# Last stage, VectorE's program: two blocks of normalization work moved ahead of the gating of the attention output

## The edit

Two blocks of VectorE's list in a step move forward; no instruction is added or taken away, and the waits are the same. The statistics of the experts' sums (two instructions) move from behind the rotated queries to straight behind the sums. The scaling of tile s-6 with gamma and beta and its statistics (four instructions) move from behind the statistics of the recurrence's output to between the state and the gated output `y`.

```diff
                     e.scalar_tensor_tensor(d["ym"][:], YG[1][i % 4][:], weight[:, 1, t:t + 1], d["ym"][:], ALU.mult,
                                            ALU.add).then_inc(S["y1"], 1)
+                for i in tile(s, 1, NT):
+                    e.wait_ge(S["y1"], i + 1)
+                    norm_stats(e, S, "0", i, B[i % 2]["ln0"], B[i % 2]["ym"][:], 3)
                 for i in tile(s, 5, NT):
                     st = B[i % 2]["state"]
...
                     o.then_inc(S["st"], 1)
+                for i in tile(s, 6, NT):
+                    d, n = B[i % 2], B[i % 2]["ln1"]
+                    e.scalar_tensor_tensor(d["yn"][:], d["y"][:], n.mv[:, 0:1], gamma[:], ALU.subtract,
+                                           ALU.mult).then_inc(S["ga"], 1)
+                    e.wait_ge(S["ga"], i + 1)
+                    e.wait_ge(S["rs1"], 2 * i + 2)
+                    if i >= 2:
+                        e.wait_ge(S["ap2"], i - 1)
+                    e.scalar_tensor_tensor(d["yb"][:], d["yn"][:], n.rs[:], beta[:], ALU.mult,
+                                           ALU.add).then_inc(S["ap1"], 1)
+                    e.wait_ge(S["ap1"], i + 1)
+                    norm_stats(e, S, "2", i, d["ln2"], d["yb"][:], 3)
                 for j in late(s):
...
                 for i in tile(s, 4, NT):
                     rotated_queries(e, i)
-                for i in tile(s, 1, NT):
-                    e.wait_ge(S["y1"], i + 1)
-                    norm_stats(e, S, "0", i, B[i % 2]["ln0"], B[i % 2]["ym"][:], 3)
                 for i in tile(s, 7, NT):
                     if s >= DRAIN:
                         sum_stats(e, i)
...
-                for i in tile(s, 6, NT):
-                    d, n = B[i % 2], B[i % 2]["ln1"]
-                    e.scalar_tensor_tensor(d["yn"][:], d["y"][:], n.mv[:, 0:1], gamma[:], ALU.subtract,
-                                           ALU.mult).then_inc(S["ga"], 1)
-                    e.wait_ge(S["ga"], i + 1)
-                    e.wait_ge(S["rs1"], 2 * i + 2)
-                    if i >= 2:
-                        e.wait_ge(S["ap2"], i - 1)
-                    e.scalar_tensor_tensor(d["yb"][:], d["yn"][:], n.rs[:], beta[:], ALU.mult,
-                                           ALU.add).then_inc(S["ap1"], 1)
-                    e.wait_ge(S["ap1"], i + 1)
-                    norm_stats(e, S, "2", i, d["ln2"], d["yb"][:], 3)
```

## What the kernel has to compute

```
x = x + _layernorm(_L0_attn_ref(_layernorm(x)))      # windowed attention
x = x + _layernorm(_L0_ffn_ref(_layernorm(x)))       # experts, two of eight, and a shared one
x = x + _layernorm(_L1_attn_ref(_layernorm(x)))      # linear attention with a causal mask
x = x + _layernorm(_L1_ffn_ref(_layernorm(x)))       # gated recurrence

# _L1_attn_ref
q, k, v = silu(x @ Wq), silu(x @ Wk), x @ Wv         # then rotated by theta
energy = einsum('bhnd,bhmd->bhnm', q, k) * tril
out = einsum('bhnm,bhmd->bhnd', energy, v) @ Wo
out = out * sigmoid(x @ G1 @ G2)
out = (out - mean(out)) / sqrt(var(out) + 1e-5) * gamma + beta

# _L1_ffn_ref, one step
c = sigmoid(xt @ wf.T + c @ uf.T + bf) * c + sigmoid(xt @ wi.T + c @ ui.T + bi) * tanh(xt @ wc.T + c @ uc.T + bc)
h = tanh(xt @ wo.T + c_final @ uo.T + bo)
```

## The kernel as it stood

| what | value |
|---|---|
| time, median of 3 runs (lowest to highest) | 1384.47 us (1384.04 to 1385.6) |
| the profiled execution: its own time, its span | 1385.35 us, 1383.6 us |
| busy over the span: TensorE, VectorE, ScalarE, GpSimd | 96%, 69%, 48%, 56% |
| busy from 1100 to 1200 us: TensorE, VectorE, ScalarE, GpSimd | 93.97, 84.32, 60.18, 77.28 us |
| granted clock of TensorE from 1100 to 1200 us | 1.00 |
| `yn` and `yb` of one tile, in a step that runs beside additions of GpSimd | 0.77 and 0.83 us |
| the same in the step after it | 0.45 and 0.48 us |
| statistics of one tile: first and second instruction | 0.43 and 0.18 us |

### Profiler output for the unedited kernel

The page is one execution under the profiler, slowest core; times in us unless marked ns, Lnnn a source line. Parts: engine busy times, 40 slices in busy tenths (PEclk is TensorE's granted clock), DMA queues, the critical chain, the costliest instruction groups (busy, mean ns, idle before and its releaser), DMA issues.

```text
span 1383.6 us, 36011 instructions
## 1 busy us (share of the span) xinstructions
PE 1327.8 (96%) x12576; PEld 1135.8 (82%) x12576; DVE 953.9 (69%) x2367; ACT 666.8 (48%) x1822; POOL 773.4 (56%) x1278
## 2 busy tenths in 40 slices
PE   7999999999999999999999999989999999999996
PEld 6888888787987878787878789878888888888895
DVE  5888888486456656666666543477887888878775
ACT  4666666312534333333333333345556565665654
POOL 3556565315665545455546422646677777776534
PEclk9999999999999999999999999999999999999999
DMA  5443444253112222222212224622222222222100
GB/s 159 120 118 113 121 126 131 71 177 119 44 42 70 54 50 54 62 54 63 54 47 62 55 69 132 201 72 74 78 65 75 75 71 89 63 73 64 36 14 31
DMA packets 157329, 112.44 MB, mean 81 GB/s; under 512 B 52448, under 2 KB 144352, under 8 KB 157152
## 3 DMA queue, kind: packets, MB, share of 16 engines
q1 hardware_dynamic: 144256, 91.51, 22.4%
q0 software_dynamic: 11520, 17.06, 4.8%
q10 hardware_dynamic: 1376, 1.57, 0.3%
HBM read 67.88 MB, written 38.01 MB: 77 GB/s over the span
## 4 chain that ended last, share of the span: by engine, by line
PE 81%; DVE 12%; issue 4%; ACT 1%; POOL 1%; DMA 0%; DVEq 0%; POOLq 0%; ACTq 0%
PE wa_P L1293 10%; PE wa_Y L1305 6%; PE wa_qv L1293 6%; PE wa_Z L1305 5%; PE wa_xk L1293 5%; DVE la_ln_st L1481 3%; PE la_E L1812 3%; PE wa_Y L474 2%; PE wa_xk L525 2%; PE wa_S L461 2%; PE wa_S L1186 2%; PE wa_qv L534 2%; PE la_E L1822 2%; PE la_G L1683 2%; PE wa_qv L537 2%
## 5 line engine op out<-in xcount | busy, mean ns | idle before, releaser
L1084 POOL DMA_INDIRECT slot_xa<-xn,source x240 | 239.5, 998 | 222.0 <-DVE lane_w L1262 100.7
L1293 PE MATMUL wa_P<-ex_xT,lane_w 128*128 128x256 f32 (+1 forms) x476 | 97.9, 357 | 0.1
L1490 POOL TENSOR_SCALAR la_ln_ve<-la_ln_mv 128x1 f32<-128x1 f32 x128 | 30.1, 236 | 111.1 <-DVE la_ln_mv L1483 104.8
L1293 PEld LDWEIGHTS wa_P<-ex_xT,lane_w 128*128 128x128 f32 x476 | 81.4, 190 | 12.8 <-issue 3.7
L2302 POOL DMA_INDIRECT la_a<-yg,place x64 | 68.1, 1063 | 34.1 <-issue 14.5
L1160 ACT COPY lane_w<-w 128x256 f32 x204 | 77.7, 383 | 10.5 <-issue 9.7
L1494 POOL TENSOR_TENSOR la_ln_rs<-la_ln_ve,consts 128x1 f32<-128x1 f32 x128 | 74.5, 582 | 10.6
L1987 DVE TENSOR_TENSOR la_em<-la_E,consts 128x512 f32<-128x512 f32 x128 | 79.0, 678 | 0.9 <-PE la_E L1928 0.9
L1160 DVE COPY lane_w<-w 128x256 f32 x204 | 60.3, 297 | 14.9 <-issue 13.9
L1177 DVE COPY stage<-w 128x768 f32 (+1 forms) x96 | 50.8, 529 | 24.3 <-issue 18.2
L1293 PE MATMUL wa_qv<-lane_w 128*128 128x256 f32 (+1 forms) x272 | 58.3, 357 | 0.2
(11 more groups left out here) (366 smaller groups left out, 3935.3 us busy)
## 6 DMA issues: line engine op xcount, KB each, us to landing
w<-in_w SPq DMA_DIRECT2D x32, 320.0 KB, 3.6
yg<-ex_yo SPq DMA_DIRECT2D x26, 256.0 KB
w<-in_w SPq DMA_DIRECT2D x16, 384.0 KB, 4.5
wa_xa<-in_x SPq DMA_DIRECT2D x32, 128.0 KB, 2.1
x<-wa_xo SPq DMA_DIRECT2D x32, 128.0 KB, 1.7
xn<-wa_xn SPq DMA_DIRECT2D x32, 128.0 KB, 1.8
xn1T<-wa_x1T SPq DMA_DIRECT2D x32, 128.0 KB, 2.3
tables<-ex_cs SPq DMA_DIRECT2D x16, 256.0 KB
```

The costliest lines, as they stand in the source:

```text
L1084: e.indirect_dma_start(rows_in[:, a * KC * BLOCK:(a + 1) * KC * BLOCK], None, quarters, bass.IndirectOffsetOnAxis(ap=source[:, a, slot:slo ...
L1293: o = e.matmul(hb[m % len(hb)][:, x * w:(x + 1) * w], lanes[:, m % RING, k, x * P:(x + 1) * P], xT[n % 2][:, k, 0:w], start=(k == 0), stop ...
L1490: e.tensor_scalar(ln.ve[:], ln.mv[:, 1:2], LN_EPS, None, ALU.add).then_inc(S[f"rs{tag}"], 1)
```

## Forecast, written ahead of the run

TensorE was taken to bound the last stage; 0.7 us won in one step kind and nothing in the other gave 8 to 9 us, less 2 to 3 and 1 to 2 us: 1380 us, 8 times in 10 between 1373 and 1388.

## On the chip

New time over old: 1.0076, so slower.

The changed kernel takes 1393.05 us (median of 6 runs, 1391.45 to 1397.12) against 1383.55 us for the kernel before (median of 6, 1380.67 to 1385.6): the ratio is 1.0076, 95% interval 1.0056 to 1.0096. It is slower by 0.8%, clear of the noise, where faster was forecast.

A forecast was written before the change was run, and what follows sets the result against it.

The forecast's parts named there:

- TensorE stands still at the head of a step until the mask is done: Last stage, head of each step: TensorE waits until VectorE has masked the first energies, 19.4 us over 25 steps.
- the blocks fill idle time ahead of `y`: VectorE, idle 1.87 and 1.44 us in alternate steps, runs both blocks there; TensorE's waits of 1.18 and 0.43 us vanish.
- `y` would be about 0.6 us late and TensorE would lose 0.45 us at the transposes of the keys in every step: Gated output about 0.6 or 0.65 us late; the key transposes had 0.2 us of slack, so TensorE loses some 0.45 us.
- the term for GpSimd: GpSimd's additions partly meet the moved scaling in steps where they missed it before, costing another 1 to 2 us.
- strongest way to the other side: GpSimd slows the scaling in both step kinds, y over 1 us late: 1389 us; slower overall had chance 0.24.
- the blocks are longer than the idle time ahead of `y`: Ahead of the gated output, the blocks take 2.79 us in one step kind, about 2.1 us in the other, exceeding the hole.
- The 2 to 3 us that the prediction charged to the steps near the start: Steps near the stage's start have no wait for the mask, so they only pay, some 2 to 3 us.

## Afterwards

### Why the prediction was wrong

**The main cause.** The kernel got 9 us slower because one instruction of the moved scaling, `yb`, now stands ahead of the gated output `y` and is held up there by GpSimd: it took 1.94 us in nine steps, instead of 0.48 us where nothing meets it, since GpSimd's two additions to the recurrence's output (0.7 us each) ran in the same moment. TensorE waited 2.15 us for `y` in each of these steps. With the whole change and only these additions moved to a later place, `yb` took 0.48 us, the wait was 0.69 us, and the kernel took 1374.2 us instead of 1393.05 us, 9 us less than before the change. With one of the two additions `yb` took 1.26 us and the kernel 1381.0 us. The same move of the additions without the change brought only 5 us (1378.2 us), so their later place by itself accounts for 5 of the 19 us that it brought in the changed kernel.

**That TensorE stands still at the head of a step until the mask is done, and that the blocks fill idle time ahead of `y`: right.** The wait for the mask, 19.4 us over the stage, vanished, and VectorE's idle time ahead of `y` shrank from 49.1 us to under 2 us. A pair of successive steps less TensorE's waits was 27.2 to 27.5 us in all seven kernels, so what counts is indeed only how long it waits, and where.

**That `y` would be about 0.6 us late and TensorE would lose 0.45 us at the transposes of the keys in every step: the number came out in one kind of step, by luck, and was far off in the other.** In the steps without GpSimd's additions to the recurrence's output the loss was 0.45 us, but not by the terms that were added up. `ym` was no longer held up by GpSimd's sums with the residual (0.48 us twice instead of 0.96 and 0.77), while the two instructions of the recurrence's cell ahead of it were (1.53 instead of 0.61 us), and the rotation of the keys began 0.6 instead of 0.1 us after TensorE's first product with the state. In the steps with the additions the loss was 2.15 us. The failed step is the term for GpSimd: the prediction gave 1 to 2 us in all for its additions meeting the scaling. It took the 0.83 us that `yb` took beside them before the change for the price of such a meeting; beside the same additions, met at another moment, it was 1.94 us. Against no meeting, the extra 1.46 us times nine are 13 us. Against what the prediction had counted in such a step, `yb` took 1.11 us more, `yn` 0.29 us less (0.48 instead of 0.77) and `ym` 0.77 us more: 1.6 of the 1.7 us by which the wait exceeded the forecast. The prediction had named the mechanism as its strongest way to the other side, but at 0.2 us a step.

**What was not seen at all: the change also moves GpSimd's work.** Before the change GpSimd waited for VectorE's statistics for 2.41 and 1.15 us in each step without additions. With both blocks early these two waits are gone (one of 1.43 us for later statistics stands there), and in the steps with additions GpSimd begins its sums 2.7 us and the two additions 2.6 us earlier, counted from TensorE's first product with the state. The sums then ran beside `ym`, 0.77 us more, and the additions beside `yb`. Either block alone moves GpSimd less: with the statistics alone moved the additions stayed at 7.4 us after that product, with the scaling alone they came at 6.6 us, after `y`; with both at 4.8 us. This goes with each block alone being good (1368.3 us for the statistics, 1361.2 us for the scaling) and both together bad.

**That the blocks are longer than the idle time ahead of `y`: hardly borne out.** With the whole change and the two additions out of the way `y` was still late, and TensorE waited 0.69 and 0.60 us a pair, where it waited for nothing with the scaling alone; that goes with the 13 us between 1374.2 and 1361.2 us. But GpSimd's sums still held `ym` up there, for 0.76 us in one step and 0.48 us in the next. By an estimate from the starts of `y` in these traces, about 0.1 us of wait in a pair would be left without that. No run moved the sums alone, so how the rest divides stays open.

**The clock.** A part of the loss is TensorE's clock. It was granted 1.2 GHz instead of 2.4 GHz right after three of the nine waits of 2.15 us, and each of these steps took 1.7 us more, 5 us in all. The traces with waits of at most 1.5 us show no such stretch in the same part of the stage (1000 to 1300 us). The six runs of the changed kernel fit this: 1391.5 us with a mean granted clock of 0.993, 1397.1 us with 0.989. But six of the nine waits were followed by full clock, and near 944 us five of the seven traces show 1.2 GHz with no wait above 0.44 us ahead of it, behind products of a single column. That the longer waits bring it about fits these traces, but no run tested it by itself.

**The sum.** From the gated output of step 12 to that of step 30 the stage took 262.9 us before and 275.3 us after: nine pairs of 30.0 instead of 29.1 us (8 us) and three stretches at the lower clock (5 us). With the additions later it took 258.6 us. The whole kernel changed by 3 us less than this part. The rest lies ahead of step 12, where the changed kernel's trace was 4 us ahead. Of these, 3.6 us stood already at the gated output of step 5 (897.3 against 900.9 us), and they are not shown to come from the change: with only GpSimd's additions moved, which start in step 13, that output came at 895.0 us, and the trace of the kernel before has a granted clock of 0.63 and 0.51 between 896 and 900 us, which the others do not have. The 2 to 3 us that the prediction charged to the steps near the start did not show: from the gated output of step 5 to that of step 12 it took 96.8 us before and 96.2 us after.

**VectorE and GpSimd on one port.** The Trainium skill, "SBUF — State Buffer", section "Who interferes with whom", states that a VectorE instruction with two SBUF inputs contends with a GpSimd instruction that reads SBUF, and that the loser blocks fully and does not share. The traces agree, with durations on GpSimd being rough: `yb` reads `yn` and beta from SBUF and ended 0.3 us after the last addition, whether one (1.26 us) or two (1.94 us) stood in its way, and the addition was not slower for it. The same page of the Trainium skill, section "SBUF: two separate sides", states that whichever of the two starts first gets the pair for the whole instruction. The trace doesn't bear this out by its start times: `yb` started at 1190.27 us, the addition at 1190.51 us, and `yb` was the one held up, 0.24 us after it had started. The measurement decides for this kernel.

### What to carry to other kernels

Before work is moved into idle time ahead of a wait, look at what the other engine that uses the same port does at that time, and at what it will do there once its own inputs come earlier: the same instruction took 0.83 us in one meeting and 1.94 us in another, once begun 0.4 us after the start of GpSimd's first addition and once 0.2 us ahead of it. Try blocks one at a time: here either was a gain of 15 or 22 us and the two together a loss of 9 us. Here an instruction with two SBUF inputs was best placed where nobody waited for it, and GpSimd's additions beside VectorE's mask of the energies, which reads PSUM: it took 2.48 us with them beside it and without.

### What the runs showed of the hardware

- The same instruction on 128 x 256 fp32 took 0.48 us alone, 0.83 us beside additions of GpSimd when it started in the midst of the first, and 1.94 us when it started 0.24 us ahead of the first of two that followed without a gap: it ended 0.3 us after the second. With only one addition it took 1.26 us. The additions took 0.7 us each in the last two cases, and 0.9 us each where VectorE came in between.
- TensorE's granted clock was 0.50 for at least 3.2 us right behind three of nine waits of 2.15 us, in a stage in which it was otherwise busy over 90% of the time. It was 0.50 as well for 3.2 us from 943.8 us on, behind products of a single column and no wait above 0.44 us.
- GpSimd's sums on 128 x 256 made two VectorE instructions of 128 x 128 fp32 with two SBUF inputs take 1.53 us instead of 0.61 us, and two of 128 x 256 take 1.73 us instead of 0.96 us.
